# Tiles 5 to 8 transposed by DMAs instead of TensorE, and the loads of tiles 9 to 16 asked for later

### Which function is being tuned?

```python
def reference(x, w_in, w_out, w1, b1, w2, b2):      # x: (4, 4096, 1024) f32
    xn = layernorm(x)                               # (x - mean) / sqrt(var + 1e-5)
    v = (xn @ w_in.T).reshape(B, L, 8, 128).transpose(0, 2, 1, 3)
    probs = gaussian_attn_weights(L)                # 8 heads: std 1, 2, 4, 8, offset -std
    att = einsum('hqk,bhkd->bhqd', probs, v).transpose(0, 2, 1, 3).reshape(B, L, 1024)
    h = relu(xn @ w1 + b1)
    return x + att @ w_out.T + (h @ w2 + b2)
```

### Which lines change?

Tiles 5 to 8 are transposed by DMAs on SP's queue as well, which no longer wait for the load of tile 14; each waits for its normalised tile alone. The small load of biases moves behind the transposition of tile 11. TensorE's transpositions and ScalarE's copies of tiles 5 to 8 go. The loads of tiles 9 to 16 are asked for behind GpSimd's roots of tiles 6 to 12. ScalarE's first deviation of tile 6 stands ahead of two more copies, and those of tiles 10 to 13, 14 and 16 behind later groups.

```diff
-XT = 9
+XT = 5
+LX = 9
+LOADS_BEHIND = {6: (9,), 7: (10, 11), 8: (12,), 9: (13,), 10: (14,), 11: (15,), 12: (16,)}
...
-ROOT_BEHIND = {18: 9, 19: 10, 20: 11, 21: 12, 23: 13, 24: 14, 26: 15, 27: 16}
+ROOT_BEHIND = {18: 9, 20: 10, 21: 11, 22: 12, 24: 13, 25: 14, 26: 15, 28: 16}
...
             sync.dma_start(xin(0)[:, :], xp[0:128, :]).then_inc(s_x[0], 16)
-            sync.wait_ge(s_x[6], 16)
-            sync.dma_start(small_sb[:, :], small[:, :]).then_inc(s_small, 16)
-
-            sync.wait_ge(s_x[NT - 3], 16)
             for t in range(XT, NT):
                 sync.wait_ge(s_xn, t + 1)
                 sync.dma_start_transpose(
                     xn.rearrange("p (c n) -> p c n", c=8)[:, :, t * 128:(t + 1) * 128],
                     xntm[t % NSLOT][:, :]).then_inc(s_xd[t - XT], 16)
+                if t == 11:
+                    sync.dma_start(small_sb[:, :], small[:, :]).then_inc(s_small, 16)
...
-            for t in range(6, NT):
+            for t in range(6, LX):
                 load_x(t)
...
             for t in range(NP, NT):
                 root(t)
+                for u in LOADS_BEHIND.get(t, ()):
+                    load_x(u)
...
-            transposes(5)
             for i in range(12, NV5):
                 values(i)
             for t in range(5, NT):
                 values(NV5 + 2 * (t - 5))
-                if t + 1 < XT:
-                    transposes(t + 1)
                 values(NV5 + 2 * (t - 5) + 1)
...
             rstd(5)
             for i in range(9, 12):
                 value_out(i)
-            xn_out(5)
-            value_out(12)
-            value_out(13)
             rstd(6)
-            value_out(14)
-            value_out(15)
+            for i in range(12, 16):
+                value_out(i)
             rstd(7)
             value_out(16)
...
                 if t == 5:
                     rstd(8)
-                if t + 1 < XT:
-                    xn_out(t + 1)
                 if i in ROOT_BEHIND:
```

### What does the profiler show before the change?

The page is one execution under the profiler, slowest core; times in us unless marked ns, Lnnn a source line. Parts: engine busy times, 40 slices in busy tenths (PEclk is TensorE's granted clock), DMA queues, the critical chain, the costliest instruction groups (busy, mean ns, idle before and its releaser), DMA issues.

```text
span 593.5 us, 7781 instructions; the slowest of 8 cores (591.8 to 593.5 us)
## 1 busy us (share of the span) xinstructions
PE 584.2 (98%) x3016; PEld 283.4 (48%) x3016; DVE 163.7 (28%) x270; ACT 138.8 (23%) x238; POOL 67.3 (11%) x84
## 2 busy tenths in 40 slices
PE   7899999999999999999999999999999999999998
PEld 6654474544444444444444444444444444444444
DVE  5578044534003031211212030303021221203033
ACT  2665550100330302121121303030212112130300
POOL 8023000797200000000000000000000000000000
PEclk9999999999999999999999999999999999999999
DMA  8996667740592001903500072090000000212034
GB/s 192 243 307 112 88 128 100 118 67 1 70 170 45 0 2 24 114 4 50 94 0 1 0 97 45 1 141 2 0 1 1 0 1 1 89 54 106 36 124 161
DMA packets 26419, 41.41 MB, mean 70 GB/s; under 512 B 9616, under 2 KB 9872, under 8 KB 26384
## 3 DMA queue, kind: packets, MB, share of 16 engines
q0 software_dynamic: 12752, 29.36, 28.6%
q1 hardware_dynamic: 13632, 11.56, 6.6%
HBM read 51.40 MB, written 8.39 MB: 101 GB/s over the span
## 4 chain that ended last, share of the span: by engine, by line
PE 96%; DMA 2%; DVE 0%; POOL 0%; issue 0%; DVEq 0%; ACT 0%; ACTq 0%; POOLq 0%
PE pb L351 37%; PE pb L332 37%; PE pb L275 9%; PE pb L313 9%; PE pb L295 2%; DMA acc<-xp 2%; PE pb L259 0%; POOL acc L177 0%; DVE xntm L428 0%; DVE st L404 0%; POOL win_sb L180 0%; DVEq L406 0%; DVE acc L479 0%; ACT rs L486 0%; DVE nw L420 0%
## 5 line engine op out<-in xcount | busy, mean ns | idle before, releaser
L351 PE MATMUL pb<-w2p,hid 128*128 128x512 bf16 (+1 forms) x1032 | 223.5, 377 | 0.0
L332 PE MATMUL pb<-xn,w1p 128*128 128x512 bf16 x1024 | 223.5, 379 | 0.0
L479 DVE TENSOR_TENSOR acc<-pb,acc 128x512 f32<-128x512 f32 x129 | 88.7, 687 | 353.1 <-PE pb L351 353.1
L571 ACT ACTIVATE hid<-pb,small_sb 128x512 bf16<-128x512 f32 x128 | 87.9, 687 | 368.7 <-PE pb L332 368.7
L351 PEld LDWEIGHTS pb<-w2p,hid 128*128 128x128 bf16 x1032 | 101.0, 98 | 120.2
L332 PEld LDWEIGHTS pb<-xn,w1p 128*128 128x128 bf16 x1024 | 100.1, 98 | 120.9
L275 PE MATMUL pb<-win_sb,xn 128*128 128x512 bf16 (+1 forms) x328 | 60.5, 343 | 2.1 <-DMA win_sb<-wint 1.1
L313 PE MATMUL pb<-wout_sb,att 128*128 128x512 bf16 x256 | 55.6, 379 | 0.0
L275 PEld LDWEIGHTS pb<-win_sb,xn 128*128 128x128 bf16 x328 | 31.5, 98 | 28.5 <-issue 3.1
L313 PEld LDWEIGHTS pb<-wout_sb,att 128*128 128x128 bf16 x256 | 24.9, 98 | 29.8
L242 POOL TENSOR_TENSOR acc<-acc,b_sb 128x1024 f32<-128x1024 f32 x16 | 37.2, 2344 | 6.1 <-DVE acc L442 6.1
(11 more groups left out here) (35 smaller groups left out, 87.0 us busy)
## 6 DMA issues: line engine op xcount, KB each, us to landing
w1p<-w POOLq DMA_DIRECT2D x4, 2048.0 KB, 19.8
w2p<-w POOLq DMA_DIRECT2D x4, 2048.0 KB, 17.6
out<-acc SPq DMA_DIRECT2D x31, 256.0 KB, 2.0
acc<-xp POOLq DMA_DIRECT2D x15, 512.0 KB, 25.8
win_sb<-wint POOLq DMA_DIRECT2D x4, 512.0 KB, 16.8
wout_sb<-woutt POOLq DMA_DIRECT2D x1, 2048.0 KB, 17.3
acc<-xp SPq DMA_DIRECT2D x1, 512.0 KB, 3.6
xh<-xp POOLq DMA_DIRECT2D x1, 512.0 KB, 34.9
```

The costliest lines, as they stand in the source:

```text
L332: mm = pe.matmul(pb[4 + g1 % 4][:, :], w1p[p % 2][:, col:col + 128], xn[:, dc * TOK + c * 512:dc * TOK + (c + 1) * 512], start=(dc == 0), ...
L351: mm = pe.matmul(pb[g2 % 4][:, 0:n], hid[i % 2][:, b * 512 + tt * 128:b * 512 + (tt + 1) * 128], w2p[p % 2][:, b * 1024 + col:b * 1024 + c ...
L479: v.tensor_tensor(dst, pb[g2 % 4][:, 0:n], dst, op=ALU.add).then_inc(s_fin, 1)
L571: sc.activation(hid[i % 2][:, b * 512:(b + 1) * 512], pb[4 + g1 % 4][:, :], AF.Relu, bias=small_sb[:, blk:blk + 1]).then_inc(s_relu, 1)
```

### How long did it take before?

| what | value |
|---|---|
| time, median of 3 runs | 597.44 us (597.43 to 597.95) |
| time of the profiled execution | 595.07 us |
| span in the profile, slowest core | 593.5 us (591.8 to 593.5) |
| TensorE matmul busy | 584.2 us, 98% of the span |
| VectorE, ScalarE, GpSimd busy | 163.7, 138.8, 67.3 us |
| share of the chain that ended last, TensorE / DMA | 96% / 2% |
| transpositions by TensorE, 72 matmuls | 5.5 us busy |
| copies behind them by ScalarE, 9 | 9.0 us busy |
| DMA engines' busy share from 30 to 35, 40 to 45, 50 to 55 us | 0.99, 0.72, 0.55 |

### Faster or slower?

Slower: a run takes 1.9% more time than it did.

| what | before | after |
|---|---|---|
| time, median | 597.57 us | 608.34 us (607.79, 608.34, 610.52) |
| ratio, 95% interval | | 1.0194 (1.0172 to 1.0216), slower by 1.7 to 2.2% |
| time of the profiled execution | 595.07 us | 608.34 us |
| span in the profile, slowest core | 593.5 us | 606.7 us |
| span in the profile, fastest core | 591.8 us | 591.6 us |

A forecast was written before the change was run, and what follows sets the result against it. TensorE was taken to bound the kernel: 597.44 us, less 1.8 for four transpositions, plus 0.5 for waiting, gave 596.1 us, range 594.9 to 599.0.

The forecast's parts named there:

- Four transpositions by TensorE cost 4 x 0.44 = 1.8 us, all on its path.: Values stage, tiles 5 to 8: dropping TensorE's transpositions, each standing between two matmul groups, saves 1.8 us.
- A tile transposed by DMA lands 3.1 us after it is asked for; tile 6 is needed at 39.5 us and there at 38.8 us.: Values stage, tile 6: normalised at 35.7 us, plus 3.1 us for the DMA, it lands before TensorE's need at 39.5 us.
- Loads and transpositions share the DMA engines, and one margin fails by some tenths of a microsecond.: Values stage, tiles 5 to 8: one tile's margin was expected to fail on the shared DMA engines, entered as 0.5 us.
- the unlikely case: Tiles 5 to 8: transpositions land after 7.7 us and delay loads, TensorE stalls 4 us, 599.6 us; chance of slower 0.22.
- The stalls don't add up: the largest counts.: Values stage: of TensorE's stalls for late tiles only the largest was to count, with 0.5 us in the sum.

### Why was the prediction wrong?

The prediction was 596.1 us (594.9 to 599.0), a small gain; measured were 608.34 us, ratio 1.0194. The main cause: the DMA transpositions from tile 5 on were in flight together with 512 KB tile loads on the same 16 DMA engines, and landed after up to 17.9 us instead of 3.1, so that TensorE waited 11.9 us for them (tiles 6 to 9 and 11) on the slowest core. With the loads of tiles 9 to 16 cut from 512 KB to 16 KB at their place and every transposition kept, all waits for transpositions were gone, and the ratio went from 1.0194 to 0.9972. With these loads asked for up front as in the kernel before, so that the transpositions fell into them on every core, it was 1.0203; there the short packets of a transposition took turns one for one with the long ones of the loads (524 against 527 in 6 us).

- **Four transpositions by TensorE cost 4 x 0.44 = 1.8 us, all on its path.** Right. With the late loads cut to 16 KB the changed kernel took 593.47 us against 595.26 us for the kernel before, 1.8 us less; the stage from tile 4's transposition to the convolution shrank by 2.0 us, from 53.5 to 51.5.
- **A tile transposed by DMA lands 3.1 us after it is asked for; tile 6 is needed at 39.5 us and there at 38.8 us.** This step failed. The 3.1 us came from a stretch in which the loads were nearly through (in the kernel before the first transposition starts when tile 14 has landed), and it was used for a stretch in which they were not. The instants before it were good: tile 7 was normalised at 38.34 us, 6 us ahead of its turn. But its DMA took 13.7 us.
- **Loads and transpositions share the DMA engines, and one margin fails by some tenths of a microsecond.** The mechanism was right and the size off: the term was put at 0.5 us and measured 11.9 us of waiting. The row that gave the scale was in view: an 18 KB load that took 7.7 us while tile loads were under way. The prediction used it for the unlikely case only, with a stall of 4 us; and even this row was too low a price, for the transpositions of tiles 7, 8 and 9 took 13.7 to 17.9 us.
- **"The stalls don't add up: the largest counts."** Wrong. Tiles 6, 7, 8, 9 and 11 each brought a wait of its own: 1.41 + 7.87 + 1.28 + 0.59 + 0.79 us. Tiles 8 and 9 were normalised in time, at 41.97 and 45.93 us, but landed 17.6 and 17.9 us after they were asked for. The loads asked for behind GpSimd's roots fell back too: that of tile 15 was asked for at 58.6 us here, and at 48.0 us on core 2, which got away.
- **Not foreseen:** the clock. With the wait of 7.87 us the granted clock fell, to 0.53 in the mean from 47 to 55 us, and the sixteen matmuls behind the wait took 6.29 us instead of 3.61. On the slowest core the stage from tile 4's transposition to the convolution grew from 53.5 to 92.68 - 25.59 = 67.1 us, by 13.6 us. Of these 11.9 are waits for transpositions and 2.7 the clock, less the 1.8 saved: 12.8 us. The other 0.8 us would be the way in which waits are counted (an estimate): in an unbroken stream the last matmul of a row ends 0.17 us behind the start of the next row (38.18 + 0.61 against 38.62 us in the kernel before), and this overlap is lost five times.
- **Late asking was not the cause.** With the loads asked for late but tiles 5 to 8 transposed by TensorE, the ratio was 1.0012 (0.9998 to 1.0026).

In the profiled run half of the cores got away: cores 1, 2, 5 and 6 ended at 591.6 to 592.5 us, with transpositions that landed after 4.6 to 5.4 us in the median. In the three other runs only one or two did, cores 3 and 7 once and core 5 twice. From 44 to 52 us the slowest core moved 1.02 MB and core 2 2.04 MB, both with their DMA engines full: on the slowest core a packet of a transposition took 2.2 times as long, one of a load 1.6 times. What decides between the two isn't settled. That the traffic of loads is needed for it is shown; the step by which the packets themselves grow longer is not. And the cores that got away hardly gained: their stage took 52.9 to 53.6 us, against 53.5 in the kernel before, since even there TensorE waited 1.1 to 1.8 us for transpositions.

### What carries over to other kernels?

A landing time read from a quiet stretch holds for a quiet stretch: before a DMA is moved, look at what the other queues have in flight where it will go, and take the landing of the nearest small transfer in that stretch as the least that it will cost (7.7 us here, against up to 17.9). A transfer of many short packets (a transposition: 256 KB in over a thousand packets) was hurt most here by a deep queue of long ones, since it got one turn for each of theirs. Work on TensorE that costs 0.44 us a tile and waits for no DMA is worth more than a free DMA that may land 18 us after it is asked for, in front of an engine that is 98% busy, all the more as the longest wait also cost clock (2.7 us).

### What did the runs show of the hardware that was not expected?

- With the loads asked for up front and queued deep, transposition and load packets went through one for one: 524 and 527 in 6 us on core 0, 0.13 MB and 1.94 MB, and within 1% on every core. At this pace the packets of one transposition take about 12 us (an estimate); with 16 KB loads beside them, those of eleven transpositions kept the DMA engines busy for 49.7% of 32 us, which is 1.4 us for each.
- With loads and transpositions mixed, the same 8 us moved 2.04 MB on one core and 1.02 MB on another, at a DMA share over 1 on both, and which cores got away from the waits changed from run to run.
- A zeroing of eight 128x1024 tiles by GpSimd (from 9.02 to 16.30 us) held a single normalising operation of VectorE for 8.69 us instead of 0.81. The Trainium skill describes in "SBUF — State Buffer", section "SBUF: two separate sides", an exclusive lock on a port pair that VectorE and GpSimd share, held for a whole instruction. The trace agrees in that VectorE was held beside GpSimd's work, but not in the length: it was held until all eight GpSimd instructions in a row were done. By the profile's starts, which are rough on GpSimd, VectorE was 0.86 us ahead of the first of them; what the hold began with isn't shown.
